# Two blocks of one core's program end behind a barrier of semaphores, without the DRAIN of GpSimd

**Profiler page.** How to read it: one execution, slowest core, us unless ns; L and a number is a source line. 1 busy time by engine, 2 the same in 40 slices (tenths; PEclk the granted TensorE clock), 3 DMA queues, 4 the chain that set the end, 5 groups by cost and what they waited for, 6 DMA issues and landing times.

```text
span 421.5 us, 8456 instructions
## 1 busy us (share of the span) xinstructions
PE 373.5 (89%) x2962; PEld 339.5 (81%) x2962; DVE 309.6 (73%) x475; ACT 261.8 (62%) x508; POOL 260.0 (62%) x190
## 2 busy tenths in 40 slices
PE   7398999996799988999999899999998298999994
PEld 7297988896664377899998789999898297998994
DVE  2844454472699699999999999999979845544561
ACT  2314333341397999999999999999645414433330
POOL 7054666654001009999999999999960054666643
PEclk9679999999699999999999999999999689999999
DMA  6928592210300168654444344434337321121110
GB/s 197 346 61 253 131 406 64 47 33 32 101 0 4 30 165 20 150 158 132 126 158 155 125 126 166 144 130 130 108 117 285 90 40 41 38 47 46 40 39 25
DMA packets 42730, 47.47 MB, mean 113 GB/s; under 512 B 13313, under 2 KB 34370, under 8 KB 42178
## 3 DMA queue, kind: packets, MB, share of 16 engines
q1 hardware_dynamic: 37634, 39.72, 31.7%
q0 software_dynamic: 2944, 6.13, 6.1%
q10 hardware_dynamic: 2112, 1.08, 1.2%
HBM read 37.38 MB, written 9.54 MB: 111 GB/s over the span
## 4 chain that ended last, share of the span: by engine, by line
ACT 35%; PE 16%; DVE 15%; POOL 3%; issue 2%; another core or an unknown queue 1%; DMA 1%; POOLq 0%; DVEq 0%; ACTq 0%
ACT phase L1050 16%; ACT phase L1060 14%; PE psum L660 9%; PE psum L672 5%; DVE xc L1287 4%; DVE phase L966 3%; POOL w_sb L885 2%; DVE x_tok L1012 1%; ACT dt L920 1%; DVE xc L1283 1%; PE psum L1151 1%; PE psum L1183 1%; POOL phase L373 1%; DMA phase<-token_rows,token_row 1%
## 5 line engine op out<-in xcount | busy, mean ns | idle before, releaser
L885 POOL TENSOR_TENSOR w_sb<-phase,w_sb 128x1024 f32<-128x1024 f32 x62 | 144.7, 2378 | 0.0
L966 DVE TENSOR_TENSOR_SCAN phase<-phase,psum 128x1024 f32<-128x1024 f32 x64 | 142.1, 2272 | 3.0 <-PE psum L1133 2.3
L660 PE MATMUL psum<-phase 128*128 128x128 f32 x736 | 92.1, 277 | 4.6 <-ACT phase L559 2.9
L660 PEld LDWEIGHTS psum<-phase 128*128 128x128 f32 x736 | 86.5, 192 | 6.8 <-ACT phase L559 3.5
L373 POOL DMA_INDIRECT phase<-token_rows,token_row x46 | 47.2, 1027 | 55.3 <-DVE token_row L475 25.8
L1050 ACT ACTIVATE phase<-dtxT,B_cols 128x256 f32<-128x256 f32 x192 | 79.9, 495 | 0.2
L1151 PE MATMUL psum<-ident,w_sb 128*128 128x128 f32 x512 | 67.5, 276 | 3.3 <-DVE silu_z L959 0.9
L1060 ACT ACTIVATE phase<-dt,neg_A 128x1024 f32<-128x1024 f32 x64 | 69.6, 1136 | 0.0
L496 DVE TENSOR_TENSOR phase<-phase,psum 128x512 f32<-128x512 f32 x46 | 31.4, 684 | 45.1 <-PE psum L660 21.8
L1151 PEld LDWEIGHTS psum<-ident,w_sb 128*128 128x128 f32 x512 | 56.5, 141 | 8.7 <-POOL w_sb L885 6.9
L1124 PE MATMUL psum<-ident,phase 128*128 128x128 f32 x384 | 55.6, 276 | 1.5 <-DVE phase L966 0.6
(11 more groups left out here) (180 smaller groups left out, 401.5 us busy)
## 6 DMA issues: line engine op xcount, KB each, us to landing
w_sb<-c_rows SPq DMA_DIRECT2D x32, 512.0 KB, 3.9
w_sb<-ffn_w SPq DMA_DIRECT2D x16, 512.0 KB, 7.3
B_diag<-dt SPq DMA_DIRECT2D x4, 1024.0 KB
phase<-B_diag SPq DMA_DIRECT2D x32, 128.0 KB, 3.8
w_sb<-ffn_w SPq DMA_DIRECT2D x8, 256.0 KB, 7.8
token_rows<-x_tok SPq DMA_DIRECT2D x4, 264.0 KB, 4.9
token_rows<-x_tok ACTq DMA_DIRECT2D x4, 264.0 KB, 6.0
x_tok<-attn_x SPq DMA_DIRECT2D x4, 256.0 KB, 4.1
```

The lines of the kernel that those rows point to most:

```text
L660: last = nc.tensor.matmul(psum[:, 2 * k + part, c * P:(c + 1) * P], w1_tile[:, t % W1_RING, part * F + c * P:part * F + (c + 1) * P], xsT_ ...
L885: nc.gpsimd.tensor_tensor(hC[:, k % HC_RING, :], H[:, k % H_RING, :], C_sb[:, j % C_RING, :], ALU.mult).then_inc(M["hC_ready"], 1)
L966: nc.vector.tensor_tensor_scan(H[:, k % H_RING, :], dA[:, k % DECAY_RING, :], dBx_bank[k % SLOTS], 0.0, ALU.mult, ALU.add).then_inc(M["sca ...
```

**Timings so far.**

| | before |
|---|---|
| median of 3 runs without the profiler | 411.99 us (411.01 to 413.42) |
| span of the profiled execution | 421.5 us |
| own time of the profiled execution beside its span | not given by the page |
| TensorE, VectorE, ScalarE, GpSimd busy in the span | 373.5, 309.6, 261.8, 260.0 us |
| first block ends (last instructions under L693) | at 107.9 to 108.0 us of the span |
| second block ends (last instructions under L1237) | at 421.4 to 421.5 us of the span |

**Task.**

```python
x = L0_attn_x                                                  # (2, 1024, 128)
x = x + 0.5 * ffn(layernorm(x), router_w, router_b, w1, w2)
x = x + mamba(layernorm(x), W_in, conv_w, ..., ln_g, ln_b)
x = x + 0.5 * ffn(layernorm(x), router_w, router_b, w1, w2)

def ffn(x, router_w, router_b, w1, w2):                        # 8 experts, 512 hidden
    route = softmax(x @ router_w + router_b)
    max_prob, max_ind = max(route), argmax(route)              # each token goes to one expert
    a, g = split(x @ w1[max_ind])
    return (silu(a) * g @ w2[max_ind]) * max_prob

def mamba(x, ...):                                             # 256 channels, 16 states
    xc, z = split(x @ W_in)
    xc = silu(conv4(xc)); dt, Bm, Cm = projections(xc)
    h_t = exp(dt_t * A) * h_{t-1} + (dt_t * xc_t) * B_t        # over 1024 steps
    return layernorm(((h_t . C_t) + xc * D_skip) * silu(z) @ W_out) * ln_g + ln_b
```

**Change tried.** Both blocks are opened with an option that changes how they close. The other four engines still retire with a DRAIN; GpSimd does not, and the engines then meet at a barrier that is made of semaphore instructions alone. Nothing inside the blocks changes: SyncE's waits for the landing of the scatters are the same.

```diff
@@ -690,7 +690,7 @@
-        with nc.Block() as block:
+        with nc.Block(no_gpsimd_drain=True) as block:
             @block.sync
             def _(sp):
                 sp.dma_start(router_sb[:], router_w).then_inc(loaded_small, 16)
```

**Estimate beforehand.** Engines' standstill at the two block ends was taken as the whole question, set by who arrives last. First block 0, second -2.2, new barriers +0.1: 411.99 - 2.1 = 409.9 us, range 408.9 to 412.4.

**Outcome.** Faster: a run takes 0.6% less time than it did.

| | before | after |
|---|---|---|
| median | 411.99 us (411.01 to 413.42) | 409.57 us (409.05 to 410.62) |
| median in a second series of both | 412.27 us | 409.48 us |
| span of the profiled execution | 421.5 us | 407.8 us |

The ratio is 0.994, 95% interval 0.9916 to 0.9964: 2.4 us by the medians, between 1.5 and 3.5 us by the interval. The second measurement gives 0.994 again (0.9918 to 0.9963). The forecast was 409.9 us.

A forecast was written before the change was run, and what follows sets the result against it.

The forecast's parts named there:

- First block, 0 us: End of first block: removing GpSimd's DRAIN gains 0, since SyncE's landing wait and four reloads end later, by 0.3 us.
- both barriers gain: Rival: the first barrier, covered by 0.3 us only, gains too if SyncE is quicker; 408.9 to 409.7 us, chance 0.12.
- Second block, -2.2 us: End of second block: without GpSimd's DRAIN SyncE arrives last, and its wait of 2.4 us falls to 0.2: -2.2 us.
- The tail of 1.9 to 2.0 us: Sign at the second block: time from end of last scatter to end of span, 4.1 us before the change.
- The new barrier, +0.05 a block: Both closing barriers: arrival moves from the DRAIN to an instruction of its own, +0.05 us a block, +0.1 in all.
- The sum, 409.9 us: Whole kernel: -0 - 2.2 + 0.05 + 0.05 = -2.1 us, taken from the median 411.99.
- The wait only moves behind the span: Rival, kernel end: GpSimd's 3.8 us go on regardless and something behind the block waits; 412.1 us, chance 0.27.
- The debt: Rival: tidying skipped at the first block falls due at the second feed-forward part's first gather; 413.7 us, chance 0.06.

**Why the prediction was right.**

**First block, 0 us.** Right. The DRAIN there ended 0.3 us ahead of SyncE, before and in the run with the option at the second block alone, and with the option at the first block alone nothing is gained at that barrier (4.43 us from the last scatter to the first work behind it, and 4.38 before). The rival "both barriers gain" (0.12) falls by these rows. The times agree, since the option at the second block alone gives the whole gain, but they could not tell 0.2 us.

**Second block, -2.2 us.** Right. From last scatter to end of span it is 4.0 us with the DRAIN and 1.9 without it, in two kernels with the same barrier: -2.1, or -2.2 before rounding. The tail of 1.9 to 2.0 us that the prediction named is there.

**The new barrier, +0.05 a block.** Right. The arrival did move to an instruction of its own: +0.06 us at the first barrier (4.44 and 4.43 in two kernels with the option there, 4.38 and 4.36 in two without). At the second it can't be told from nothing.

**The sum, 409.9 us.** 409.57 and 409.48 were measured. The sum by the rows is -2.1 us and the medians say -2.4 and -2.8, with intervals that hold 2.1. On one side step the prediction was wrong without harm: it took the 9.5 us between span and median for the profiler's. In every run made since, time and span of one execution differ by 1.68 to 1.95 us, the time being the longer, and the execution that was profiled was not a typical one.

**The wait only moves behind the span (0.27).** Wrong, twice over: the 1.7 to 1.8 us around the span are the same with and without the DRAIN, and inside the kernel the 3.8 us are not spent unless a DRAIN is there. The Trainium skill, "Runtime: NRT & Kernel Launch", section "The launch sequence", has a barrier behind the kernel that waits for all engines. No row here shows that barrier. If it lies within the time measured, it found nothing to wait for; whether anything is paid outside that time, between two executions, these runs can't show. The first DRAIN of the next program does not pay: it took 0.188 us in the changed kernel as in the earlier trace rows, and 0.187 or 0.188 in every profile here.

```profile
L1527 POOLq DRAIN  x1: 188/188/188, 0.4 to 0.4; - x1
```

**The debt (0.06).** Wrong for this kernel, in which nobody collects it: its first two gathers of the second feed-forward step took 1.02 and 1.04 us, and 1.02 and 1.03 with the hand-written DRAINs. The prediction read their 1.25 and 1.17 in the earlier trace rows as a state being set up; they belong to the untypical execution alone, and no other profile has them. The later scatters tell nothing either: they took 0.97 to 1.00 us in these two profiles, and most of them 1.2 in some others, with and without DRAINs. But the idea was nearer to the truth than its chance said. There is a debt; a gather, a memset or a barrier does not pay it, the next DRAIN of the same execution does, in full. With the option at the first block alone the price is the 3.8 us that the rival named, and the kernel is slower than before. What the prediction lacked was that the two halves of the change are not independent. It gave each DRAIN a length that belongs to the place, and the length belongs to the transfers issued since the last one. That this did no harm is luck of the change: it takes both DRAINs out, and a change that took out the covered one alone would have been forecast at 0 and measured 4.4 us slower.

**What to carry to other kernels.**

Cost a barrier by who arrives last, not by its longest instruction: of two DRAINs of 5.1 us one was worth nothing and the other 2.2. If one of several GpSimd DRAINs is to go, it is the one that others wait for, and one in idle time should rather be kept: a covered DRAIN empties the account that a later, uncovered one would settle. One could also be put into idle time for that; the rows of the two DRAINs in idle time support it, but it was not timed by itself. A barrier without the DRAIN does not say that GpSimd has finished; something else must, here SyncE's wait for every scatter. And when a barrier opens earlier, look at what was timed by it, such as warming matmuls.

**What the runs showed of the hardware.**

- A DRAIN of GpSimd costs by the number of indirect transfers since its last DRAIN: 0.034 and 0.041 us with none, 3.83 us with 46 (started 5 or 211 us after the last of them), and an end 7.6 us behind the last with 92. That is 0.083 us each. All transfers here move 128 rows, so whether it goes by the transfer or by the row is open. Waiting for landings adds nothing to the 3.8 us: the DRAIN ends 3.8 us behind the last scatter at a block's end, where the landing comes within that time, and takes 3.83 us where all has landed. Alone the landing is seen: with one transfer under way a DRAIN ended some 1.3 us behind it (closing DRAIN of the run with many DRAINs: 414.1 + 2.5, scatter to 415.3).
- By these rows the semaphore instructions of GpSimd's list run ahead of its own engine. With SyncE's work moved away, its EVENT_SEMAPHOREs at the barrier stood at 96.8 and the other engines began the second block at 96.96, while its last scatter started at 96.97. The same move with more warming shows it again (96.6 to 96.7 against 96.85):

```profile
L693 POOLq EVENT_SEMAPHORE  x2: 17/17/17, 96.8 to 96.8; - x2
```

- TensorE's clock around 320 us differs between executions of one kernel: 1.00 in one profile of the changed kernel from 318 to 322 us, 0.62 in the other, and its last scatter came 1.3 us later there behind the first block's last. That may be a part of the spread between executions (408.45 to 411.38 in the second series), against which the 2.1 us of this change had to be measured.
